# Late rows in three buffers, loaded two steps ahead, and the layer norm's pass on VectorE

## The edit

The late rows get three buffers of their own. Tile `t` of a batch is added in step 6, 7, 8, 9, 10, 11, 14 or 15 after the start of the batch's last group (6 to 13 for the last batch), and its load is issued two steps before that. The store of a tile is issued one step after its add. The pass `(x - mean) * rstd` goes from GpSimd to VectorE, in the same steps 4 and 5, behind the score maxima of the step. The residual `x + xn` of the second tile, and the two stores that follow it, go from step 7 of one group to step 0 of the next, there between the `move` of the step and the two `load_x`, the second of which takes the buffer that this store frees.

```diff
@@ -52,7 +52,7 @@
     XR = 2
     PR = 8
     SR = 8
-    LR = 1 + TPQ
+    LR = 3
     NR = -(-CAP // P)
     RW = 4
     RS = 4
@@ -83,33 +83,15 @@
         turned_count[s_, jj_] = moved[jj_ == 1]
 
 
-    ready_at = {}
+
+    late_add_at, late_load_at = {}, {}
     for b_ in range(B):
         for t_ in range(NT):
-            last_q = b_ * QB + QB - 1
-            ready_at[b_ * NT + t_] = last_q * NT + 5 if t_ < 4 else (last_q + 1) * NT + 1
-    late_load_at, late_add_at = {}, {}
-    ready, staged, n_ready, step_no = [], [], 0, 0
-    while n_ready < NTOK or ready or staged or step_no < NS + 3:
-        ahead_ = LR if step_no >= NS else 1
-        if staged and len(staged) >= (ahead_ if ready else 1):
-            late_add_at[step_no] = staged.pop(0)
-        if ready:
-            late_load_at[step_no] = ready.pop(0)
-            staged.append(late_load_at[step_no])
-        while n_ready < NTOK and ready_at[n_ready] == step_no:
-            ready.append(n_ready)
-            n_ready += 1
-        step_no += 1
-    LAST_STEP = step_no
-    late_slot = {tt: (tt % LR if tt // NT == B - 1 else 0) for tt in range(NTOK)}
-    late_uses = {}
-    slot_uses, slot_prev = [0] * LR, [0] * LR
-    for tt_ in range(NTOK):
-        r_ = late_slot[tt_]
-        slot_uses[r_] += 1
-        late_uses[tt_] = (slot_uses[r_], slot_prev[r_])
-        slot_prev[r_] = tt_ + 1
+            after = (6, 7, 8, 9, 10, 11, 14, 15)[t_] if b_ < B - 1 else 6 + t_
+            late_add_at[(b_ * QB + QB - 1) * NT + after] = b_ * NT + t_
+    for step_, tt_ in late_add_at.items():
+        late_load_at[step_ - 2] = tt_
+    LAST_STEP = max(late_add_at) + 2
 
     with ExitStack() as ctx:
         def sem(name):
@@ -192,9 +174,8 @@
         far_rows = sb1("far_rows", [2 * NT, 2, P], F32R)
         far_pick_r = sb1("far_pick_r", [2 * NT, NT], F32R)
         ao = sb1("ao", [P, NT, E])
-        late = sb1("late", [P, E])
+        late = sb1("late", [P, LR, E])
         stage_v = sb1("stage_v", [P, TPQ, E])
-        late_place = [late[:], stage_v[:, 0, :], stage_v[:, 1, :]]
         raw_qkv = [vn[:].rearrange("p a t c -> p (a t c)"), ao[:, 0:4, :].rearrange("p t e -> p (t e)"),
                    ao[:, 4:8, :].rearrange("p t e -> p (t e)")]
         tab_rows = q_land[0:NX, :, :].bitcast(F32).rearrange("n c t -> n (c t)")[:, 0:2 * CAP]
@@ -822,6 +803,16 @@
                 e.tensor_scalar(rstd[:].bitcast(I32), veps[:].bitcast(I32), -0.5, float(0x5F3759DF), ALU.mult,
                                 ALU.add).then_inc(s_seed, 1)
 
+            def layer_norm(tt):
+                q, j = divmod(tt, TPQ)
+                w.wait_ge(s_newton, 12 * (q + 1))
+                if q:
+                    w.wait_ge(s_xturn, tt - TPQ + 1)
+                    w.wait_ge(s_xnst[j], 16 * q)
+                    w.wait_ge(s_resadd, tt - TPQ + 1)
+                e.tensor_scalar(xn[:, j, :], res[:, tt % XR, :], moments[:, j, 0:1], rstd[:, j:j + 1], ALU.subtract,
+                                ALU.mult).then_inc(s_xn, 1)
+
             def weights_lo(i):
                 for k in range(KT):
                     w.wait_ge(s_wturn, KT * i + k + 1)
@@ -984,6 +975,8 @@
                         for tt in range((q + 2) * TPQ, (q + 3) * TPQ):
                             norm_stats(tt)
                         norm_scale(q + 2)
+                    if T in (4, 5):
+                        layer_norm((q + 2) * TPQ + T - 4)
                 if s < NS:
                     turned(s)
                 if T == 1 and q > 0 or T == 5:
@@ -1060,6 +1053,8 @@
             for tt in range(TPQ):
                 norm_stats(tt)
             norm_scale(0)
+            for tt in range(TPQ):
+                layer_norm(tt)
             weights_lo(0)
             for tt in range(TPQ):
                 x_lo(tt)
@@ -1069,6 +1064,8 @@
             for tt in range(TPQ, 2 * TPQ):
                 norm_stats(tt)
             norm_scale(1)
+            for tt in range(TPQ, 2 * TPQ):
+                layer_norm(tt)
             for t in range(TPQ):
                 v_add(0, t)
             for tt in range(TPQ, 2 * TPQ):
@@ -1167,16 +1164,6 @@
                     e.tensor_tensor(rstd[:], rstd[:], newton[:], ALU.mult).then_inc(s_newton, 1)
                     n += 4
 
-            def layer_norm(tt):
-                q, j = divmod(tt, TPQ)
-                w.wait_ge(s_newton, 12 * (q + 1))
-                if q:
-                    w.wait_ge(s_xturn, tt - TPQ + 1)
-                    w.wait_ge(s_xnst[j], 16 * q)
-                    w.wait_ge(s_resadd, tt - TPQ + 1)
-                e.tensor_scalar(xn[:, j, :], res[:, tt % XR, :], moments[:, j, 0:1], rstd[:, j:j + 1], ALU.subtract,
-                                ALU.mult).then_inc(s_xn, 1)
-
             def residual(tt):
                 w.wait_ge(s_xn, tt + 1)
                 e.tensor_tensor(res[:, tt % XR, :], res[:, tt % XR, :], xn[:, tt % TPQ, :],
@@ -1234,10 +1221,10 @@
                 if s not in late_add_at:
                     return
                 tt = late_add_at[s]
-                r, t = late_slot[tt], tt % NT
-                w.wait_ge(s_late[r], 16 * late_uses[tt][0])
+                r, t = tt % LR, tt % NT
+                w.wait_ge(s_late[r], 16 * (tt // LR + 1))
                 w.wait_ge(s_norm, 8 * (tt // NT) * QB + 8 * (QB - 1) + (4 if t < 4 else 8))
-                e.tensor_tensor(ao[:, t, :], ao[:, t, :], late_place[r], ALU.add).then_inc(s_resdone, 1)
+                e.tensor_tensor(ao[:, t, :], ao[:, t, :], late[:, r, :], ALU.add).then_inc(s_resdone, 1)
 
             def step(s):
                 q, T = divmod(s, NT)
@@ -1254,10 +1241,10 @@
                 if q + 2 < NQ:
                     if T == 3:
                         newton_steps(q + 2)
-                    if T in (4, 5):
-                        layer_norm((q + 2) * TPQ + T - 4)
-                    if T in (6, 7):
-                        residual((q + 2) * TPQ + T - 6)
+                    if T == 7:
+                        residual((q + 2) * TPQ)
+                if T == 0 and 0 < q < NQ - 1:
+                    residual((q + 1) * TPQ + 1)
                 if T == 1 and 0 < q <= NQ or T == 5 and q < NQ:
                     normalize(s - 2)
                 late_add(s)
@@ -1306,15 +1293,11 @@
 
             newton_steps(0)
             for tt in range(TPQ):
-                layer_norm(tt)
-            for tt in range(TPQ):
                 residual(tt)
             for which in range(2):
                 for f in range(KT):
                     stage_split(0, which, f)
             newton_steps(1)
-            for tt in range(TPQ, 2 * TPQ):
-                layer_norm(tt)
             for j in range(4):
                 copy_q(0, j)
             for tt in range(TPQ, 2 * TPQ):
@@ -1402,12 +1385,10 @@
                 if s not in late_load_at:
                     return
                 tt = late_load_at[s]
-                r = late_slot[tt]
+                r = tt % LR
                 w.wait_ge(s_sum[tt % XR], 16 * (tt // XR + 1))
-                w.wait_ge(s_resdone, late_uses[tt][1])
-                if r:
-                    w.wait_ge(s_vst, 16 * NQ)
-                e.dma_start(late_place[r], sum_rows[tt * P:(tt + 1) * P, :]).then_inc(s_late[r], 16)
+                w.wait_ge(s_resdone, tt - LR + 1)
+                e.dma_start(late[:, r, :], sum_rows[tt * P:(tt + 1) * P, :]).then_inc(s_late[r], 16)
 
             def late_store(s):
                 if s not in late_add_at:
@@ -1434,12 +1415,14 @@
                         move(q + 1, 1, 1)
                     if T == 6:
                         store_v(q + 1)
-                if T in (6, 7) and q + 2 < NQ:
-                    norm_out((q + 2) * TPQ + T - 6)
+                if T == 7 and q + 2 < NQ:
+                    norm_out((q + 2) * TPQ)
+                if T == 0 and 0 < q < NQ - 1:
+                    norm_out((q + 1) * TPQ + 1)
                 if T == 0 and 0 < q < NQ - 2:
                     for tt in range((q + 2) * TPQ, (q + 3) * TPQ):
                         load_x(tt)
-                late_store(s)
+                late_store(s - 1)
                 late_load(s)
 
             def load_w(i):
```

## The program it belongs to

```python
x = L0_attn_x                                   # (8, 1024, 512) float32
xn = _layernorm(x, axis=-1)
x = x + attention(xn) + moe_ffn(xn)
# attention: q, k, v = xn @ W.T + b; raw reshape to 16 heads of 32; scores outside a band of
#   +-128 tokens are set to 0, not removed; softmax; probs @ v
def moe_ffn(xt):                                # 32 experts, top-1 router
    ...
    buf = jnp.zeros((E * C + 1, H), dtype=x.dtype).at[slot].set(xt)      # C = 320 slots of an expert
    y = jnp.einsum('ecf,efh->ech', jax.nn.silu(g) * u, w_down)
    ...
    return (xt + out_tok).reshape(B, S, H)      # so the sum has x + xn + attention + expert output
```

## Baseline

| what | before |
|---|---|
| time, median of 3 | 2427.45 us |
| the profiled execution: its own time, its span | 2422.94 us, 2421.2 us |
| busy PE, DVE, ACT, POOL | 93%, 67%, 62%, 65% |
| granted TensorE clock, 215 to 266 us, 266 to 317 us, 317 to 368 us | 1.00, 0.83, 1.00 |
| busy PE in the same three stretches of 51 us | 50.29, 36.59, 50.28 us |
| layer norm's pass on GpSimd (L1177), 128x512, x64 | 2074 ns median |
| add of the late rows on GpSimd (L1240), 128x512, x59 | 1284 ns median |
| late load, issue to landing | 3.1 us median |
| copy of a 128x512 tile on VectorE (L935) | about 0.68 us |

### Its profile

How to read it: one execution, slowest core, us unless ns; L and a number is a source line. 1 busy time by engine, 2 the same in 40 slices (tenths; PEclk the granted TensorE clock), 3 DMA queues, 4 the chain that set the end, 5 groups by cost and what they waited for, 6 DMA issues and landing times.

```text
span 2421.2 us, 57873 instructions
## 1 busy us (share of the span) xinstructions
PE 2243.6 (93%) x21300; PEld 1998.7 (83%) x21300; DVE 1611.9 (67%) x4247; ACT 1502.1 (62%) x4302; POOL 1577.1 (65%) x1885
## 2 busy tenths in 40 slices
PE   5999899979979979988997997977999999999999
PEld 4888788878868878877886886857898988989897
DVE  3788678867868768866886876875555455555553
ACT  2777668767857768776786776873444444444443
POOL 6667766767666766676666766626766666766663
PEclk9999999989989989999998998998999999999999
DMA  5555555655555565555565565546665565656561
GB/s 157 124 130 123 157 141 128 159 127 137 149 145 122 136 173 123 123 154 143 132 155 133 132 150 147 114 118 207 220 218 189 198 208 185 218 177 215 182 213 57
DMA packets 349914, 376.46 MB, mean 155 GB/s; under 512 B 169662, under 2 KB 235326, under 8 KB 347584
## 3 DMA queue, kind: packets, MB, share of 16 engines
q1 hardware_dynamic: 327616, 322.52, 48.9%
q0 software_dynamic: 22016, 50.24, 6.1%
HBM read 196.50 MB, written 88.23 MB: 118 GB/s over the span
## 4 chain that ended last, share of the span: by engine, by line
PE 67%; DVE 9%; POOL 7%; SPq 6%; issue 5%; DMA 4%; ACT 1%; POOLq 0%; DVEq 0%
PE p_proj L312 11%; PE p_turn L548 9%; PE p_score L548 9%; PE p_turn L401 8%; PE p_proj L570 7%; PE p_score L387 5%; PE p_proj L322 5%; SPq L1373 4%; PE p_att L422 4%; DVE prob L924 4%; PE p_att L570 4%; POOL xn L1177 2%; PE p_misc L521 2%; DMA late<-sum_rows 2%; POOL ao L1240 1%
## 5 line engine op out<-in xcount | busy, mean ns | idle before, releaser
L924 DVE CUSTOM_DVE_ANT_0 prob<-p_score,mask 128x384 f32<-128x384 f32 x768 | 578.6, 832 | 161.7 <-PE p_score L387 158.5
L667 ACT ACTIVATE prob<-prob,neg_max 128x384 f32<-128x384 f32 (+1 forms) x1024 | 595.2, 582 | 16.7
L387 PE MATMUL p_score<-ks,qn 96*128 96x384 f32 (+1 forms) x1024 | 345.1, 395 | 112.5 <-DMA ks<-ks 77.6
L401 PE MATMUL p_turn<-ident,prob 128*128 128x128 f32 x2816 | 432.7, 278 | 4.6 <-ACT prob L667 4.3
L312 PE MATMUL p_proj<-xt,wt 128*128 128x256 f32 x3072 | 395.6, 283 | 8.2 <-DVE xt L842 6.1
L312 PEld LDWEIGHTS p_proj<-xt,wt 128*128 128x128 f32 x3072 | 385.9, 191 | 16.0 <-issue 16.0
L401 PEld LDWEIGHTS p_turn<-ident,prob 128*128 128x128 f32 x2816 | 333.5, 142 | 32.8 <-issue 6.3
L681 ACT ACTIVATE probT<-p_turn 128x512 f32<-128x512 f32 x448 | 262.8, 587 | 135.3 <-PE p_turn L401 134.9
L387 PEld LDWEIGHTS p_score<-ks,qn 96*128 96x128 f32 x1024 | 173.3, 195 | 169.5 <-DVE row_max L924 70.6
L1198 POOL CAST stage<-stage 128x256 fp32r<-128x256 f32 x256 | 101.8, 398 | 311.0 <-ACT stage L636 309.3
L1211 POOL CAST qn<-q_land 96x1024 fp32r<-96x1024 f32 x128 | 255.1, 1994 | 0.0
(11 more groups left out here) (136 smaller groups left out, 4066.8 us busy)
## 6 DMA issues: line engine op xcount, KB each, us to landing
q_land<-stage SPq DMA_DIRECT2D x512, 64.0 KB, 2.0
ks<-stage SPq DMA_DIRECT2D x512, 64.0 KB, 2.3
wraw<-in_L_ffn_w_gate SPq DMA_DIRECT2D x32, 1024.0 KB, 5.7
wraw<-in_L_ffn_w_up SPq DMA_DIRECT2D x32, 1024.0 KB, 6.5
wraw<-in_L_ffn_w_down SPq DMA_DIRECT2D x32, 1024.0 KB, 5.1
res<-in_L_attn_x SPq DMA_DIRECT2D x64, 256.0 KB, 3.0
sum_rows<-res SPq DMA_DIRECT2D x64, 256.0 KB, 3.2
xn_rows<-xn SPq DMA_DIRECT2D x64, 256.0 KB, 3.1
```

The source lines that it names most:

```text
L387: e.matmul(p_score[:, g % 2, 0:CH * nj * TT], qn[:, row + T * TT:row + (T + 1) * TT, :].rearrange("p t c -> p (t c)"), ks[q % 2][:, :, row ...
L401: m = e.transpose(p_turn[:, n % 2, g * P:(g + 1) * P], prob[:, (s * QH + g) % SR, jj * P:(jj + 1) * P], ident[:])
L667: a = e.activation(prob[:, slot, 0:wd], prob[:, slot, 0:wd], ACT.Exp, bias=neg_max[:, par, T, g:g + 1], scale=SCALE, accum_out=row_sum[:, ...
L924: e.tensor_tensor_reduce(prob[:, slot, 0:CH * wd].rearrange("p (t c) -> p c t", c=CH), p_score[:, g % 2, 0:CH * wd].rearrange("p (c t) -> ...
```

## Forecast, written ahead of the run

TensorE was taken as nearly always busy in the attention phase except at seven batch turns. 2427 - 108 (turns) - 4 (end) - 3 (first norms) + 15 (left at turns) + 12 (norm and queue) = 2339 us, range 2312 to 2375.

## Timing with the edit

Faster: a run takes 1.6% less time than it did.

The changed kernel takes 2389.01 us (median of 4 runs, 2384.29 to 2394.1) against 2426.77 us before (median of 4): a ratio of 0.9841, 95% interval 0.9823 to 0.9859. It is 38 us faster, where 88 us were forecast, and lies outside the range.

What follows compares the result with a forecast made beforehand.

Steps and rivals of the forecast that it cites:

- The turns between batches: Attention phase, seven batch turns: GpSimd's waits for late rows delay the keys; ending them saves 108 us, less 15 us left.
- The lower clock: In TensorE's idle stretch at a batch turn: counted within the 17.5 us that the examined turn costs, without its own size.
- The norm on VectorE: Steps 4 and 5: some 0.6 us a pass; with the queue's wait 0.4 us for each of 30 groups, 12 us.
- GpSimd's load: Attention phase: without the layer norm's 2.07 us passes and waits for rows, GpSimd's work fits in each step.
- The queue's wait in step 0: Every group: SyncE's queue waits about 3 us for the sum's store; next move lands 379.6, wanted 378.9; within the 12 us.
- The rival outcome: Late move stalls ScalarE and so TensorE 4 us in each of 30 groups, 120 us: 2432 us; chance of slower 0.04.
- the 15 us that stay at the turns: Seven batch turns: 2 us of every turn left because SyncE's queue is crowded there, 15 us in all added back.
- Start and end: Attention phase: first norms save about 3 us; fewer adds behind the last normalization, four in place of seven, save 4 us.

## Review

### Why the prediction was wrong

**Main cause.** The changed kernel gained 38 us and not 88 mainly because VectorE's norm pass, and its `den` product behind it, stand still while GpSimd copies q. The pass takes 0.54 us alone and about 2 us when it starts inside a 2.0 us copy, `den` 1.75 us in place of 0.17. VectorE's score maxima then come later: TensorE's waits for them rose from 17.8 to 54.7 us, and each ordinary group grew from 45.70 to 47.63 us. With nothing changed but two waits that hold the copies until VectorE is through, the kernel took 2343.55 us in place of 2389.01, 45 us less, ordinary groups 46.21 us, and TensorE's waits for the maxima were back at 15.7 us.

**The turns between batches: right in mechanism, 22 us too much in size.** The prediction was that late rows loaded two steps ahead end the chain of waits on GpSimd that made the keys late. They did: waits for late rows went from 81.9 to 0.9 us and for the keys from 77.6 to 5.1 us. It had put the cost of each of seven turns at 15.5 us and left 2 us of it, a gain of 93 us. The turns had cost 60.58 - 45.70 = 14.9 us over an ordinary group, and went down to 50.48 us, 10.1 us less, so 4.8 us stayed over the old ordinary group, and the gain was 71 us. With the late rows' part alone turns took 48.9 us, and with the norm on VectorE, the copies held and the second residual back in its old step they took 48.2 us: 7 x 2.3 = 16 of the missing 22 us belong to the collision and to the residual. The lower clock, which the prediction had counted into a turn, was a small part of its cost: in the kernel before, TensorE waited 14.0 us for the keys, up to 306.7 us, and the granted clock was 0.50 (1.2 GHz) from 294.6 to 311.7 us. It was busy for 4.96 us of that stretch, so an estimate of what the clock cost is half of these, some 2.5 us. Of what stayed of a turn, 48.2 - 45.7 = 2.5 us belong to neither of the other two parts. That they are due to SyncE's crowded queue is argued from the chain of the changed kernel through one turn, and no run tried it:

```profile
263.04 4.03 DMA sum_rows<-res
...
291.64 6.28 DMA ks<-ks
...
298.17 0.77 PE p_score L368 x2
```

SyncE's queue waits 4.0 us for the sum's store to land before it may load x, goes on issuing moves, stores and loads, and the keys' doubling is issued only at 291.6; TensorE's scores follow at 298.2.

**The norm on VectorE: the step that failed.** The prediction priced it with the row of one instruction, "some 0.6 us for a pass", and charged 0.4 us a group for it and the queue together, 12 us in all; that VectorE could stand still behind GpSimd was put at nothing. The duration was right for a pass that runs undisturbed. But 26 of 64 passes lasted over 1 us, 2.0 us on average (51.9 us in all), and 27 of the `den` products, which nobody had moved, did too (47.7 us in all). Ordinary groups lost 1.94 us each, 41 us in 21 groups; 1.42 us of it, 30 us in all, came back when the copies were held. What was not asked is which GpSimd operation runs at the moment of the new VectorE operation: the list of steps had the pass beside a copy of q, in step 4 and in step 5.

**GpSimd's load: right, and worth little.** It was said that GpSimd's work would fit in each step without the norm's passes. It does. But it also fits with them, once no add waits for its row: with the norm back on GpSimd the kernel took 2355.97 us, 33 us less, and the turns 49.7 us against 50.5. With the norm alone moved to VectorE, late rows as before, it took 2429.63 us, no gain over 2426.24. Only with the copies held did the move gain something: with the late rows changed and the second residual in its old step, 2327.54 us with the norm on VectorE against 2340.52 on GpSimd.

**The queue's wait in step 0: right in kind, near in size.** The prediction saw that the sum's store holds the second load of x and with it the next move, and let it come 0.7 us late for ScalarE. ScalarE's waits for the moves rose from 2.3 to 28.2 us. With the second residual and its stores back in step 7 the kernel took 2378.12 us, 11 us less; with the norm back on GpSimd as well, 2340.52 us against 2355.97, 15 us less. So the 12 us charged are about what the queue cost, and nothing was charged for the collision. The rival outcome, that this stall would eat 120 us, did not come; its sum of 2432 us had left out the 15 us that stay at the turns, and with them it is 2447.

**Start and end: near the forecast.** 2.7 us at the start (3 were said), of which the next group lost 0.5 again, and 3.1 us behind the last loads (4 were said).

Two terms were thus mis-sized: the charge for the norm and the queue, 12 us where 41 were lost, and the turns, 93 us where 71 were gained. With the copies held, the kernel took 2343.55 us, 5 us from the 2339 us that the sum gave, but partly by luck: its turns still gained 75 us and not 93.

### What to carry to other kernels

Before an elementwise operation is moved from GpSimd to VectorE, look at what GpSimd runs at the place where it lands, and at which VectorE operations will now lie beside GpSimd's next ones: here a pass of 0.54 us became 2 us, and an untouched product of 0.17 us became 1.75 us. If they must meet, order them so that the short one goes first; here two waits were worth 45 us. And where an engine falls behind only at certain places, ask first which wait is on the round trip of a load: three buffers with the rows loaded two steps ahead and stored a step later were worth 87 us alone, and with the norm's pass on VectorE and the second residual in step 0 added, 48.5 us of them were lost again.

### What the runs showed that was not expected

- The stretching is all or nothing and depends on the operation. In the kernel after, 30 of 30 norm passes (one SBUF input and one SBUF output, float32) and 27 of 27 `den` products (two SBUF inputs) that started inside a copy of q with more left than their own length ended with it, 0.29 and 0.05 us behind. The score maxima and the copies that read PSUM did not, over 100 times inside the same copies, nor did the aggregate of the norm's statistics inside GpSimd's subtraction of `stage` (22 of 22).
- Not every GpSimd operation holds VectorE up. In the kernel before, 23 times the sum `den<-den,row_sum`, with two SBUF inputs, started inside the norm's pass on GpSimd (L1177) with 1.97 us of it to go, and took 0.18 us (median; one took 0.62 us). The same sum inside an add of late rows was stretched 3 times of 3, and inside GpSimd's rounding copy of `stage` 31 times of 31. It is not the moment alone: with the late rows' part of the change alone, the product `den` started 5 times some 0.6 us into that pass and took 0.19 to 0.21 us. Why that pass, which reads and writes SBUF, lets them by was not tried.
- At each turn GpSimd's normalization waits for a late tile to be stored to the output, 46.9 us in 7 waits, up to 7.8 us, as the store now goes out a step after its add and behind the queue's other work. Whether any of it reaches TensorE was not tried by itself.
